# Normalising attention's output straight out of PSUM instead of from a copy in SBUF

### What is the reference?

```python
def attention(x, y):                          # x: layernormed tokens, y: context
    q, k, v = heads(x @ Wq + bq), heads(y @ Wk + bk), heads(y @ Wv + bv)
    weights = softmax(q @ k.T / sqrt(32), axis=-1)
    return merge(weights @ v) @ Wo + bo

def quantised(x):                             # x: layernormed tokens
    scale = max(amax(abs(x), axis=-1), 1e-6) / 127
    x_q = clip(round(x / scale), -128, 127)
    return (x_q @ weight_q.T) * scale * weight_scale + bias

x = x + tanh(g_xattn) * attention(layernorm(x), ctx)
x = x + tanh(g_ffn) * quantised(layernorm(x))
```

### Which lines change?

VectorE no longer copies `pv_ps` into `on`; the multiplication by `inv_sum` reads `pv_ps` itself and writes `on`. TensorE's next product into `pv_ps` waits for that multiplication (`o_norm`) where it waited for the copy (`o_copied`). The four calls of `copy_o` in a step are gone; the rest of the order is as it was.

```diff
@@ attend (TensorE)
                 pe.wait_ge(p_ready, i.nth(DT, j))
                 if j > 0:
-                    pe.wait_ge(o_copied, i.nth(DT, j - 1))
+                    pe.wait_ge(o_norm, i.nth(DT, j - 1))
                     pe.wait_ge(log_done, i.nth(DT, j - 1))
@@ VectorE
-            def copy_o(i, j):
+            def normalise_o(i, j):
                 dve.wait_ge(pv_done, i.nth(DT, j))
                 if j >= 2:
                     dve.wait_ge(o_split, i.nth(DT, j - 2))
-                dve.tensor_copy(on[j % 2][:], pv_ps[:]).then_inc(o_copied, 1)
-
-            def normalise_o(i, j):
-                dve.wait_ge(o_copied, i.nth(DT, j))
                 dve.wait_ge(inv_ready, i.nth(DT, j))
-                dve.tensor_tensor(on[j % 2][:], on[j % 2][:], inv_sum[:], ALU.mult).then_inc(o_norm, 1)
+                dve.tensor_tensor(on[j % 2][:], pv_ps[:], inv_sum[:], ALU.mult).then_inc(o_norm, 1)
@@ step (VectorE)
-                copy_o(i, 0)
                 normalise_o(i, 0)
                 if n:
                     low_q(n, 0, bank_b)
-                copy_o(i, 1)
                 normalise_o(i, 1)
                 if n:
                     low_q(n, 1, bank_b)
                 if f:
                     x_statistics(f, 0)
-                copy_o(i, 2)
                 if tail:
                     dequantise(last, 2, bank_a)
                 if f:
@@
                 normalise_o(i, 2)
                 if n:
                     bias_v(n, bank_b)
-                copy_o(i, 3)
                 normalise_o(i, 3)
```

More of the change, by code:

```diff
@@ L175, in gated_layer @@
         log_done, inv_ready = sem("log_done"), sem("inv_ready")
-        o_copied = sem("o_copied")
         o_norm, o_hi_done, o_split = sem("o_norm"), sem("o_hi_done"), sem("o_split")
```

### What did one profiled run look like?

The page is one execution under the profiler, slowest core; times in us unless marked ns, Lnnn a source line. Parts: engine busy times, 40 slices in busy tenths (PEclk is TensorE's granted clock), DMA queues, the critical chain, the costliest instruction groups (busy, mean ns, idle before and its releaser), DMA issues.

```text
span 1065.7 us, 15779 instructions
## 1 busy us (share of the span) xinstructions
PE 939.2 (88%) x4960; PEld 624.2 (59%) x4960; DVE 643.0 (60%) x1305; ACT 496.9 (47%) x693; POOL 445.8 (42%) x581
## 2 busy tenths in 40 slices
PE   4869899898989999899999999899998999999775
PEld 3745748466564846557474765648474574846432
DVE  4434947557494765749484574947666484755535
ACT  4225462635536372644536255463725536262342
POOL 1124344344445435443533534453353435434235
PEclk9779998899989999899998999899998999999687
DMA  4734335171434417062441705344270534506001
GB/s 139 191 112 116 89 102 114 43 185 49 119 84 108 124 54 173 32 154 67 112 102 56 185 32 121 86 109 119 63 164 32 138 73 113 113 30 160 22 21 40
DMA packets 82830, 105.18 MB, mean 99 GB/s; under 512 B 37360, under 2 KB 38000, under 8 KB 82800
## 3 DMA queue, kind: packets, MB, share of 16 engines
q1 hardware_dynamic: 82800, 104.81, 38.3%
HBM read 24.81 MB, written 16.78 MB: 39 GB/s over the span
## 4 chain that ended last, share of the span: by engine, by line
PE 57%; SPq 11%; DVE 10%; issue 7%; DMA 7%; ACT 7%; POOL 0%; DVEq 0%; POOLq 0%; ACTq 0%
PE bank_b L338 12%; SPq L228 7%; PE bank_a L338 7%; PE scores L398 6%; PE scores L379 5%; PE pv_ps L410 5%; DMA q_stack<-neg_max_t 5%; PE sum_ps L413 5%; PE bank_a L433 3%; PE pv_ps L338 3%; ACT probs L630 3%; PE sum_ps L338 3%; SPq L235 3%; PE bank_b L363 3%; DVE row_max L810 2%
## 5 line engine op out<-in xcount | busy, mean ns | idle before, releaser
L630 ACT ACTIVATE probs<-scores 120x2048 f32<-120x2048 f32 x64 | 120.4, 1881 | 97.2 <-PE sum_ps L413 67.5
L1099 POOL TENSOR_TENSOR o_lo<-on,o_hi 128x512 fp32r<-128x512 f32 x64 | 81.8, 1278 | 189.0 <-ACT o_hi L644 189.0
L810 DVE TENSOR_REDUCE row_max<-scores 128x8 f32<-128x960 f32 x128 | 145.9, 1141 | 7.6 <-PE scores L379 7.4
L1108 POOL TENSOR_TENSOR x<-x,u_sb 128x512 f32<-128x512 f32 x64 | 83.5, 1304 | 143.3 <-DVE u_sb L896 143.3
L379 PEld LDWEIGHTS scores<-k_stack,q_stack 96*128 96x128 f32 x1024 | 131.4, 203 | 18.1 <-issue 7.8
L379 PE MATMUL scores<-k_stack,q_stack 96*128 96x120 f32 x1024 | 133.3, 286 | 9.7 <-DMA q_stack<-q_hi 4.9
L398 PE MATMUL scores<-q_stack,k_stack 98*120 98x512 f32 x256 | 79.3, 434 | 26.6 <-DMA q_stack<-neg_max_t 18.8
L338 PE MATMUL bank_b<-xt_hi,wq_hi 128*128 128x512 f32 x188 | 84.6, 450 | 17.0 <-DVE v_sb L805 12.3
L650 ACT ACTIVATE cen<-x,neg_mean 128x512 f32<-128x512 f32 x64 | 46.3, 723 | 111.6 <-DVE neg_mean L851 108.7
L834 DVE TENSOR_TENSOR on<-on,inv_sum 128x512 f32<-128x512 f32 x64 | 45.4, 709 | 84.3 <-ACT inv_sum L640 83.8
L1095 POOL TENSOR_TENSOR x<-x_in,gbo_r 128x512 f32<-128x512 f32 x64 | 81.9, 1279 | 16.9 <-DMA out_x<-x 16.8
(11 more groups left out here) (136 smaller groups left out, 1939.4 us busy)
## 6 DMA issues: line engine op xcount, KB each, us to landing
q_stack<-q_hi SPq DMA_DIRECT2D x256, 128.0 KB, 2.6
x_in<-in_x SPq DMA_DIRECT2D x64, 256.0 KB, 3.2
q_stack<-q_lo SPq DMA_DIRECT2D x128, 128.0 KB, 2.5
out_x<-x SPq DMA_DIRECT2D x64, 256.0 KB, 2.2
k_stack<-k_hi SPq DMA_DIRECT2D x128, 60.0 KB, 2.1
k_stack<-k_lo SPq DMA_DIRECT2D x64, 60.0 KB, 2.1
ctx_sb<-in_ctx_t SPq DMA_DIRECT2D x8, 360.0 KB, 3.5
probs<-in_wq SPq DMA_DIRECT2D x1, 1024.0 KB, 8.4
```

The lines of the kernel that those rows point to most:

```text
L630: act.activation(probs[0:KEYS], scores[0:KEYS], ACT.Exp, scale=SCALE).then_inc(p_ready, 1)
L810: dve.tensor_reduce(row_max[:, :, heads].rearrange("p t r -> p r t"), scores[:, 2 * half:2 * half + 2, 0:QT * KEYS].rearrange("p r (t k) - ...
L1099: pool.tensor_tensor(o_lo[:, j], on[j % 2][:], o_hi[:, j].bitcast(F32), ALU.subtract).then_inc(o_split, 1)
L1108: pool.tensor_tensor(x1[:, t], x1[:, t], u_sb[t % 2][:], ALU.add).then_inc(out_ready, 1)
```

### How fast was the old version?

| what | value |
|---|---|
| time, median of 2 runs | 1058.09 us (1055.65 to 1060.53) |
| profiled execution, span | 1065.7 us |
| TensorE matmul, busy | 939.2 us (88%) |
| VectorE, busy | 643.0 us (60%) |
| ScalarE, busy | 496.9 us (47%) |
| GpSimd, busy | 445.8 us (42%) |
| TensorE's share of the chain that ended last | 57% |

### What did the forecast say?

The prediction took TensorE to bound the kernel (busy 939.2 of 1065.7 us). It added 40 us of later bank releases to 1058 us, giving 1098, rounded up to 1099 us, with a range of 1080 to 1116 us.

### What happened to the run time?

Run time went up by 4.4%.

The kernel after takes 1106.49 us (median of 2 runs, 1106.20 to 1106.79), against 1058.09 us before: a ratio of 1.044, with an interval of 1.038 to 1.051, so 48 us more. The two profiled executions differ by 39.3 us (spans 1065.7 and 1105.0), and what follows explains that difference.

A forecast was written before the change was run, and what follows sets the result against it.

The forecast's parts named there:

- The size of the three gaps: TensorE's next product with V, waiting for the multiplication of groups 0, 1 and 2: 0.87, 0.2 and 1.41 us lost.
- the lost time adds up over 16 batches: On TensorE, 2.5 us lost in each batch makes 40 us over 16 batches.
- little of it would be taken back later: Small waits later in the batch may take back a few us; about 2 us net allowed together with the clock.
- VectorE's 44 us were off the path: Removing 64 copies of 688 ns saves 44.1 us of VectorE time, little of it on the path; it becomes idle time.
- the new gaps might lower the granted clock: New TensorE gaps can lower the clock, as in the last batch (0.72); about 2 us net allowed together with later waits.
- The base: The time of the kernel before, taken as 1058 us, to which the forecast added 40 us.

### Why was the prediction right, and where it was off?

**The main cause.** TensorE, the engine that bounds the kernel, cannot start the next group's product with V until `pv_ps` is released. The copy released it 0.8 us after the products of groups 0 and 1 were done and 1.7 us after those of group 2 (medians), while ScalarE was still in the next exponential. That was never the last release: the next product also needs the sums' bank, `sum_ps`, which the logarithm frees 2.5 us after the products. The multiplication releases `pv_ps` only after that exponential (1.88 us), the logarithm (0.59), an inverse (0.63) and itself (0.69), 4 us after the products, and so it became the last. With all the copies kept and only the release moved to the multiplication, the kernel took 1108.84 us, as slow as the change (1106.49); with the change as it is, but a multiplier that needs no wait (and group 2's multiplication where its copy had stood), it took 1062.80 us, the time of before (ratio 0.995 to 1.003). So the later release is shown to be the cause; the fused instruction without it cost nothing that shows.

**The size of the three gaps: right.** The forecast was 0.87, 0.2 and 1.41 us lost in the three handovers of a batch. Medians over the batches came out as 0.88, 0.18 and 1.43 us. They are so uneven because TensorE had other work, scores and projections, for a different time in each group: in each of the first three groups, in both kernels, the multiplication ends 3.95 us after the products (medians), and before the change the next product started 0.77, 0.09 and 1.31 us ahead of that end. After it, each starts 0.1 us behind.

**That the lost time adds up over 16 batches: right, but for the last batch.** The forecast was 40 us; the three distances grew by 38.5 us in the profiled executions. The last batch does not project queries for a next one, and there the distances went from 6.82, 6.58 and 5.79 to 5.97, 7.68 and 6.73 us: 1.2 us more in place of the 2.5 that the sum took for every batch.

**That little of it would be taken back later: right.** The rest of the batches, from the last product with V to the next batch's first, took 2.2 us less in all (699.2 to 697.0 us). One wait in it shrank: TensorE's wait for the stacked queries ahead of the scores by query went from 4.9 to 0.5 us. The prediction allowed about 2 us net for such waits and for the clock together, but its sum does not hold them: 1058 + 40 is 1098 without.

**That VectorE's 44 us were off the path: right.** With the copies gone and the bank released early, the ratio to before was 0.999. In the trace after, VectorE's idle time in front of the multiplication is 195.9 us, against 155.0 us in front of copy and multiplication before: the time saved on the copies turned into waiting.

**That the new gaps might lower the granted clock: it did not show.** The mean granted clock was 0.930 in the profile before and 0.933 in the one after, and from the first to the last product with V it was 1.00 in each of the first 15 batches of both, although in the batch at 529 to 547 us TensorE was busy for 15.48 of 18.00 us instead of 15.27 of 15.50. In the last batch, on whose low clock the warning rested, this stretch had 0.73 before and 0.75 after.

**The base: the step that was mis-sized.** The forecast of 1099 us lies 7 us below the measured 1106.5. It added 40 us to the median of two runs, 1058.09 us. Nineteen further runs of the kernel before had a median of 1063.48 us, so the change cost 43 us by that base, and with 40 us on it the forecast would have been 1103 us. What is left is within the scatter of the runs; in the profiled executions, 3.0 us lie ahead of the first product with V (77.7 instead of 74.7 us), where the change does nothing; why that stretch was longer was not tried, but in the run with groups 1 and 3 alone straight out of PSUM, which was no slower than before, it took 77.2 us as well, so this is not shown to be a cost of the change.

**What the copy was worth.** The trace after has the same idle time, about 1.4 us, in front of the fourth product of each steady batch. The Trainium skill, in "Perfetto Trace Analysis", section "Identifying Performance Opportunities", says that a gap which repeats on the engine that should be saturated can mean too little SBUF or PSUM for the next tile. The trace agrees in part: there is one `pv_ps`, and 24.5 us of waits for it in 16 batches; but with the same single bank released by a copy TensorE's idle time there was 1.7 us, and a second bank was not tried. The Trainium skill's "VectorE: DVE Perf Modes", section "Rules for kernel authors", advises either to take an operand from PSUM at the plain rate or to copy it to SBUF first if many operations follow. By the rate alone the copy is a waste here: with all copies kept and only the release moved, the multiplication took 692 ns from SBUF, and after the change it took 689 ns from PSUM. What the copy bought was the early release, 38.5 us of TensorE's time.

### What carries over to other kernels?

A copy out of PSUM may be there to free the bank, not to feed the next operation: before it is fused away, look up who waits for the bank, and when the fused operation can end. Read the gap from one batch: the end of the last input that the fused operation needs, plus its own duration, against the start of the producer's next write. Where the producer bounds the kernel and has no second bank, expect such gaps in the time nearly in full, as here (38.5 us of gaps, a span longer by 39.3 us), and expect little of time saved on an engine with room: 44 us of VectorE's bought nothing that showed.

### What did the runs show of the hardware that was not expected?

The kernel before is less steady than its first two runs suggested, and the granted clock goes with it: of the 19 further runs, those with a mean granted clock of 0.930 or less took 1069.27 to 1071.11 us, those with 0.935 or more took 1056.78 to 1062.18 us. In its profile the stretch of a batch behind the attention took between 44.8 and 49.1 us. The batch at the long end shows one such stretch at the lower clock: TensorE waited 1.50 us for the stacked queries at 178.54 us, and from 180 to 190 us the granted clock was 0.50, the lower of its two levels, though TensorE was busy for 9.37 of the 10.00 us. By stretch:

```profile
170.00:180.00 10.00, 8.50 (x52) 7.16 (x50) 8.59 (x20) 0.73 (x1) 4.96 (x9) 1.00 0.78 185
180.00:190.00 10.00, 9.37 (x46) 8.27 (x46) 8.73 (x19) 5.50 (x9) 1.74 (x5) 0.50 0.00 0
```

Such stretches stand in both kernels and add up alike: a mean of 0.930 over 1065.7 us and of 0.933 over 1105.0 us, between the levels 0.50 and 1.00, come to 149 and 148 us at the lower one. So they do not explain the difference. That they make the scatter is likely but not shown, as the 19 further runs have times and mean clocks here and no traces.
